# Attention on one core: even and odd heads of a group stacked in opposite halves of the partitions

## The edit

A stack now holds the even heads of its group from row 0 on and the odd heads from row 64 on, two heads side by side in each half. The middle index of the stacks is the group. Each load of a group takes four DMAs instead of two, each row of maxima two instead of one, and the maxima are kept in the order even heads, odd heads. The order in which PE, ScalarE and VectorE take the heads stays.

```diff
--- before.py
+++ after.py
@@ -983,8 +983,8 @@
         bvl = core.sbuf("bv_spread_lo", [P, KT, P], F32R, ctx)
         band = core.sbuf("band", [P, WIDE], F32, ctx)
 
-        qs = core.sbuf("q_stack", [P, KT, GH, TOKENS], F32R, ctx)
-        ks = core.sbuf("k_stack", [P, KT, GH, TOKENS], F32R, ctx)
+        qs = core.sbuf("q_stack", [P, GROUPS, GH // 2, TOKENS], F32R, ctx)
+        ks = core.sbuf("k_stack", [P, GROUPS, GH // 2, TOKENS], F32R, ctx)
         one_f = core.sbuf("one_f", [P, 1], F32, ctx)
         full = core.sbuf("qk_full", [P, 2, TOKENS], F32, ctx)
         qkh, qkl = (core.sbuf(n, [P, KT, 2, TOKENS], F32R, ctx) for n in ("qk_hi", "qk_lo"))
@@ -1038,12 +1038,15 @@
         x_done = s(name + "_x_updated")
         norm = Norm(core, name, tp)
         stats = Stats(core, name)
-        PER_LOAD, PER_WRITE = 16 * 2, 16 * 6
+        PER_LOAD, PER_WRITE, PER_ROW = 16 * 4, 16 * 6, 16 * 2
         first = lambda b: isinstance(b, int) and b == 0
 
-        def stack_rows(g, n):
-
-            return slice(64 * (g % 2), 64 * (g % 2) + n)
+        def stack_rows(i, n):
+
+            return slice(64 * (i % 2), 64 * (i % 2) + n)
+
+        def max_slot(i):
+            return 2 * (i % 2) + i // 2
 
         with nc.Block() as block:
 
@@ -1074,15 +1077,19 @@
                     hold(sp, turns)
                     if not first(b):
                         sp.wait_ge(s2_ready, (b - 1) * STEPS * GH + TILES * GH * (g + 1))
-                    heads = slice(GH * (g % 2), GH * (g % 2) + GH)
+                    first_head = GH * (g % 2)
                     for x, stack in enumerate((qs, ks)):
-                        sp.dma_start(as_f32(stack[stack_rows(g, STACK), m, :, :]),
-                                     scratch[m, x, :, :, heads, :]).then_inc(loaded[g], 16)
+                        for half in range(2):
+                            heads = slice(first_head + half, first_head + GH, 2)
+                            sp.dma_start(as_f32(stack[stack_rows(half, STACK), g, :, :]),
+                                         scratch[m, x, :, :, heads, :]).then_inc(loaded[g], 16)
 
                 def max_row(b, g):
                     sp.wait_ge(nmt_ready, b * GROUPS + g + 1)
-                    row = 64 * (g % 2) + STACK
-                    sp.dma_start(as_f32(qs[row:row + 1, g // 2, :, :]), as_f32(nmt[:, g % 2, :])).then_inc(rowed[g], 16)
+                    for half in range(2):
+                        row = 64 * half + STACK
+                        rows = slice(2 * TILES * half, 2 * TILES * (half + 1))
+                        sp.dma_start(as_f32(qs[row:row + 1, g, :, :]), as_f32(nmt[rows, g % 2, :])).then_inc(rowed[g], 16)
 
                 for m in range(KT):
                     write(0, m, 0, qkh_ready)
@@ -1211,14 +1218,14 @@
                         pe.wait_ge(full_ready, 2 * (KT * b + KT))
                     tokens(t, core.xh, core.xl, "v", v_ps)
 
-                def s1_unit(b, st, i):
-
-                    g, qt = st // TILES, st % TILES
-                    if qt == 0 and i == 0:
+                def s1_unit(b, st, p):
+
+                    g, qt, i = st // TILES, st % TILES, p
+                    if qt == 0 and p == 0:
                         pe.wait_ge(loaded[g], PER_LOAD * b + PER_LOAD)
-                    pe.wait_ge(max_done, (b * STEPS + st) * GH + i + 1)
-                    r = stack_rows(g, STACK)
-                    nc.tensor.matmul(s1p[i % 2][:, :], qs[r, g // 2, i, qt * P:(qt + 1) * P], ks[r, g // 2, i, :],
+                    pe.wait_ge(max_done, (b * STEPS + st) * GH + p + 1)
+                    r = stack_rows(i, STACK)
+                    nc.tensor.matmul(s1p[i % 2][:, :], qs[r, g, i // 2, qt * P:(qt + 1) * P], ks[r, g, i // 2, :],
                                      start=True, stop=True).then_inc(s1_ready, 1)
 
                 def s2_unit(b, st, i):
@@ -1227,10 +1234,10 @@
 
                     g, kt = st // TILES, st % TILES
                     if kt == 0 and i == 0:
-                        pe.wait_ge(rowed[g], 16 * b + 16)
+                        pe.wait_ge(rowed[g], PER_ROW * b + PER_ROW)
                     pe.wait_ge(exp_done, (b * STEPS + st) * GH + i + 1)
-                    r = stack_rows(g, 64)
-                    nc.tensor.matmul(s2p[i % 2][:, :], ks[r, g // 2, i, kt * P:(kt + 1) * P], qs[r, g // 2, i, :],
+                    r = stack_rows(i, 64)
+                    nc.tensor.matmul(s2p[i % 2][:, :], ks[r, g, i // 2, kt * P:(kt + 1) * P], qs[r, g, i // 2, :],
                                      start=True, stop=True).then_inc(s2_ready, 1)
 
                 def max_t(b, g):
@@ -1388,9 +1395,9 @@
                     if not (first(b) and g < 2):
 
                         if g >= 2:
-                            act.wait_ge(rowed[g - 2], 16 * b + 16)
+                            act.wait_ge(rowed[g - 2], PER_ROW * b + PER_ROW)
                         else:
-                            act.wait_ge(rowed[g + 2], 16 * b)
+                            act.wait_ge(rowed[g + 2], PER_ROW * b)
                     nc.scalar.copy(nmt[:, g % 2, :], mp[0:TILES * GH, 0:P]).then_inc(nmt_ready, 1)
 
                 def v_copy(b):
@@ -1471,10 +1478,11 @@
                     nc.vector.tensor_scalar(full[:, 0, :], tp[:, 0, :], bq[:, m:m + 1], SCALE, ALU.add,
                                             ALU.mult).then_inc(full_ready, 1)
 
-                def max_unit(b, st, i):
-                    g, qt = st // TILES, st % TILES
-                    dve.wait_ge(s1_ready, (b * STEPS + st) * GH + i + 1)
-                    nc.vector.tensor_reduce(nm[:, g % 2, i, qt:qt + 1], s1p[i % 2][:, :], AXIS_X, ALU.max,
+                def max_unit(b, st, p):
+                    g, qt, i = st // TILES, st % TILES, p
+                    dve.wait_ge(s1_ready, (b * STEPS + st) * GH + p + 1)
+                    slot = max_slot(i)
+                    nc.vector.tensor_reduce(nm[:, g % 2, slot, qt:qt + 1], s1p[i % 2][:, :], AXIS_X, ALU.max,
                                             negate=True).then_inc(max_done, 1)
 
                 def normalise_out(b, g):
```

## The program it belongs to

```python
q = x @ Wq.T + bq + ocr_bias
k = x @ Wk.T + bk
v = x @ Wv.T + bv
# 16 heads of 16 features
scores = jnp.einsum('bhsd,bhtd->bhst', q, k) / math.sqrt(HEAD_DIM)
scores = scores + _band_mask(S, scores.dtype)      # 0.1 where |s - t| <= 2
attn = jax.nn.softmax(scores, axis=-1)
out = jnp.einsum('bhst,bhtd->bhsd', attn, v)
out = out.transpose(0, 2, 1, 3).reshape(B, S, D_MODEL)
return out @ Wo.T + bo
```

## The kernel as it stood

| what | value |
| --- | --- |
| time, median of 3 runs | 4560.54 us (4506.11 to 4576.21) |
| profiled execution, its own time | 4503.82 us |
| span of the profiled execution | 4502.0 us |
| PE busy | 4111.0 us (91%) |
| DVE, ACT, POOL busy | 60%, 40%, 30% |
| mean granted clock of PE | 0.888 |
| 2000 to 2100 us, ahead of the attention stage | PE busy 94.56 of 100 us, clock 1.00 |
| 2600 to 2800 us, in the attention stage | PE busy 194.73 of 200 us, clock 0.72 |
| 3200 to 3400 us, in the attention stage | PE busy 192.34 of 200 us, clock 0.83 |
| 2820 to 2840 us, in the attention stage | clock 0.50 |
| 2870 to 2900 us, in the attention stage | clock 1.00 |
| q1, all data DMAs | 72192 packets, 130.65 MB, 12.2% |

### One profiled run, no edit

The page is one execution under the profiler, slowest core; times in us unless marked ns, Lnnn a source line. Parts: engine busy times, 40 slices in busy tenths (PEclk is TensorE's granted clock), DMA queues, the critical chain, the costliest instruction groups (busy, mean ns, idle before and its releaser), DMA issues. The chain is left out here.

```text
span 4502.0 us, 79942 instructions
## 1 busy us (share of the span) xinstructions
PE 4111.0 (91%) x27516; PEld 2969.7 (66%) x27516; DVE 2721.0 (60%) x5625; ACT 1792.8 (40%) x3205; POOL 1361.6 (30%) x1046
## 2 busy tenths in 40 slices
PE   6997888879998999997799999999999996999999
PEld 4886777768887888886344444444444445888888
DVE  5665777766665666665544564556566544666665
ACT  3443444434543333332343444445445443333333
POOL 2654222225662222223122222222222221222222
PEclk9998999999998999998665686879689768999999
DMA  3000000000001000000422222234222311000000
GB/s 94 0 0 13 1 0 0 0 1 1 0 2 34 0 0 0 0 0 16 99 58 51 62 63 56 56 71 89 57 63 65 75 29 36 15 9 14 9 14 15
DMA packets 72274, 131.72 MB, mean 29 GB/s; under 512 B 7777, under 2 KB 40945, under 8 KB 66049
## 3 DMA queue, kind: packets, MB, share of 16 engines
q1 hardware_dynamic: 72192, 130.65, 12.2%
HBM read 71.38 MB, written 58.72 MB: 29 GB/s over the span
## 5 line engine op out<-in xcount | busy, mean ns | idle before, releaser
L1477 DVE TENSOR_REDUCE neg_max_sb<-s_ps 128x1 f32<-128x512 f32 x1024 | 692.7, 688 | 715.6 <-PE s_ps L1221 710.9
L1384 ACT ACTIVATE prob_sb<-s_ps 128x512 f32<-128x512 f32 x1024 | 599.7, 599 | 821.3 <-PE s_ps L1233 812.3
L850 POOL TENSOR_TENSOR m_act_lo_sb<-m_act_sb,m_act_hi_sb 128x512 fp32r<-128x512 f32 x320 | 413.6, 1293 | 1043.1 <-ACT m_act_hi_sb L816 1043.1
L1233 PE MATMUL s_ps<-q_stack_sb,k_stack_sb 64*128 64x512 f32 x1024 | 581.6, 577 | 58.2 <-DMA q_stack_sb<-neg_max_t_sb 39.6
L1140 POOL TENSOR_TENSOR prob_sb<-prob_sb,band_sb 128x520 f32<-128x520 f32 (+1 forms) x256 | 285.0, 1113 | 1153.2 <-ACT prob_sb L1384 1153.1
L1233 PEld LDWEIGHTS s_ps<-q_stack_sb,k_stack_sb 64*128 64x128 f32 x1024 | 226.2, 224 | 535.1 <-issue 229.4
L806 ACT ACTIVATE m_silu_sb<-moe_h_ps 128x512 f32<-128x512 f32 x320 | 191.4, 598 | 967.5 <-PE moe_h_ps L761 967.5
L1221 PE MATMUL s_ps<-k_stack_sb,q_stack_sb 48*128 48x512 f32 x1024 | 528.2, 525 | 22.4 <-DMA k_stack_sb<-qk_scratch 12.4
L904 DVE TENSOR_TENSOR m_act_sb<-moe_h_ps,m_silu_sb 128x512 f32<-128x512 f32 x320 | 220.6, 689 | 502.4 <-ACT m_silu_sb L806 472.8
L529 POOL TENSOR_TENSOR f_sq_lo_sb<-f_sq_sb,f_sq_hi_sb 128x512 fp32r<-128x512 f32 x256 | 328.9, 1293 | 350.6 <-ACT f_sq_hi_sb L504 350.5
L916 DVE SCALAR_TENSOR_TENSOR x_resident_sb<-moe_y_ps,gates_sb,x_resident_sb 128x256 f32 (+1 forms) x1024 | 422.6, 474 | 0.5
(11 more groups left out here) (282 smaller groups left out, 8994.1 us busy)
## 6 DMA issues: line engine op xcount, KB each, us to landing
qk_scratch<-qk_hi_sb SPq DMA_DIRECT2D x128, 256.0 KB
q_stack_sb<-qk_scratch SPq DMA_DIRECT2D x64, 384.0 KB, 5.1
k_stack_sb<-qk_scratch SPq DMA_DIRECT2D x64, 384.0 KB, 7.0
qk_scratch<-qk_lo_sb SPq DMA_DIRECT2D x64, 256.0 KB
x_resident_sb<-x SPq DMA_DIRECT2D x4, 2048.0 KB, 17.9
out<-x_resident_sb SPq DMA_DIRECT2D x16, 512.0 KB, 2.9
moe_w_values_sb<-routed_w SPq DMA_DIRECT2D x12, 512.0 KB, 6.5
moe_w_values_sb<-shared_w SPq DMA_DIRECT2D x6, 256.0 KB, 5.2
```

What stands on the lines that cost most here:

```text
L850: nc.gpsimd.tensor_tensor(al[:, slot(e), :], act_f[:, e % 2, :], as_f32(ah[:, slot(e), :]), ALU.subtract).then_inc(low_ready, 1)
L1233: nc.tensor.matmul(s2p[i % 2][:, :], ks[r, g // 2, i, kt * P:(kt + 1) * P], qs[r, g // 2, i, :], start=True, stop=True).then_inc(s2_ready, 1)
L1384: nc.scalar.activation(prob[:, kt, i, :], s2p[i % 2][:, :], ACT.Exp).then_inc(exp_done, 1)
L1477: nc.vector.tensor_reduce(nm[:, g % 2, i, qt:qt + 1], s1p[i % 2][:, :], AXIS_X, ALU.max, negate=True).then_inc(max_done, 1)
```

## On the chip

Change in run time: +2.1%.

| | before | after |
| --- | --- | --- |
| median, 10 runs each | 4545.3 us (4470.24 to 4603.61) | 4635.7 us (4561.81 to 4686.72) |
| profiled execution, span | 4502.0 us | 4678.3 us |
| mean granted clock of PE | 0.888 | 0.838 |
| clock, 2600 to 2800 us | 0.72 | 0.54 |
| clock, 3200 to 3400 us | 0.83 | 0.57 |

The ratio is 1.0207, 95% interval 1.0116 to 1.0298: slower, and whether by more than 2% the interval leaves open. Intervals of ratios are taken over the undisturbed runs alone, so a ratio need not be the quotient of two medians. The profiled execution of before is a quick one of its kind and that of after a long one: they lie 176 us apart, the medians 90 us. So the two traces overstate the size of what they show.

The account below looks back on a forecast made before the run. The prediction took PE to bound the attention stage. From the median before, 4545.3 us, it set some 10 us of gain against 4 us more waiting for rows, and gave 4540 us, range 4450 to 4625 us.

Parts of the forecast that it names:

- 3.4 us per sequence at the lower clock: Steps 4 and 8, full of projections: eight overlaps of S2 and S1 lost, costing 3.4 us at the lower clock.
- a tenth more: PE's wait for the row of maxima, 39.6 us in all, grows by a tenth, 4 us, as the row comes in two.
- The count of junctions: Attention stage: 21 overlaps of S1 with the next head's S2 are left per sequence, against 16 overlapping pairs before.
- 1.3 us: Attention stage: net gain per sequence at the lower clock, 4.7 us gained in other steps against 3.4 us lost.
- The loads were rightly taken as free: Loads of the stacks: the same bytes in twice the DMAs, with no cost given for them.
- Half the stage at either clock: some 10 us: Attention stage: 21 us gained over 16 sequences at the lower clock, about nothing at the full one; half at each.
- The prediction's way to the slower side: Attention stage: gaps behind exp, max and rows lower the clock some 0.06, 100 us more, 4655 us; slower by over 2%: 0.18.

## Looking back

### Why the prediction was wrong

In this section S1 and S2 are the two score matmuls of a head on 48 and 64 rows, a step is four heads, a sequence is 16 steps counted from 0, and a pair is S2 of one head with the S1 that is issued right behind it.

The measured time, 4635.7 us, lies above the range of 4450 to 4625 us, and the change is slower by 2% (interval 1.2% to 3.0%), not the small gain that was forecast. **The main cause is the granted clock of PE in the attention stage, which no longer rises at steps 4 and 8.** The mean over the run fell from 0.888 to 0.838 in the profiled executions, and the share of the stage at the full clock from 52% to 21%.

1. **The overlaps that the change takes from steps 4 and 8 were what raised the clock.** Before, S2 and S1 ran at once there, in opposite halves, between full-size projections. The clock rose at step 4 or 5 in 7 of 13 sequences and at step 8 in 8; after, in none. With only these eight overlaps of a sequence put back into the new kernel it took 4433.5 us, 202 us less by the medians and some 140 us by the ratios to the kernel before, the mean clock was 0.903, and the clock rose at step 8 in all 13. The prediction saw the loss and priced it at 3.4 us per sequence at the lower clock, 54 us at most. The loss of these overlaps is enough for the whole slowdown: with them kept, the rest of the change stands at a ratio of 0.9894 (0.9729 to 1.006).

2. **The row of maxima in two DMAs makes the clock fall at step 12 on the old stacks; on the new ones its part is not shown.** The prediction counted "a tenth more" of the wait, 4 us; with all DMAs split in the kernel before, the wait did grow by 5.0 us. But that kernel took 4639.1 us against 4561.2 us. The row alone did it: 4651.9 against 4577.7 us, ratio 1.0224 (1.0144 to 1.0304), while the loads alone took 4541.1 us. A typical wait at step 12 went from 1.11 to 1.38 us, and the clock fell behind 7 of 7 such steps instead of 4 of 9. The kernel after hardly ever comes to step 12 at the full clock (once in 14 sequences of its trace, with a wait of 0.41 us), and all its waits for rows are 11.2 us, so this path is not what lowers its clock there. With one DMA for the row it took 4600.2 us, and the ratio went from 1.0207 to 1.0113; the intervals overlap.

3. **The overlaps across heads are a real gain,** worth about as much as point 1 costs. The new kernel with steps 4 and 8 restored (4433.5 us) and the old stacks with the same DMAs (4639.1 us) both overlap there; they differ in the 21 junctions across heads against eight pairs in steps 0 and 12. The difference is 206 us. No run took these overlaps away alone. So the new stacks at equal DMAs come out at about nothing (4635.7 and 4639.1 us, in two sets of runs), or about 1% slower by the kernel with one DMA per row.

The count of junctions held, but not what happens at one. The prediction let only S1 of a head overlap with S2 of the next, for 0.42 us; the trace has both S2 start together and then both S1, and the four take 1.15 us instead of 2.00. In only 11.7 of the 21 of a sequence do the two S2 start together; in the rest the second comes later. These two departures work against each other, so that the sum at a fixed clock came out near, in part by luck: three quarters of a sequence at the lower clock took 96.1 us with the old stacks and 96.7 us with the new, and the fourth, which the kernel after never ran at the lower clock in its trace, 31.3 us with the old ones and 28.5 to 28.8 us with new ones that had the pairs of steps 0 and 12 in opposite halves. That makes some 2 us net per sequence, an estimate, where 1.3 us was forecast. The loads were rightly taken as free, as far as their runs, spread over 150 us, can tell. The terms of the prediction add up to about 4555 us; the 4540 us that it gave had no term for the rest.

**The step that failed is "Half the stage at either clock: some 10 us".** It took the clock as given and summed durations. But the clock answers to what PE does, and 16 sequences repeat the answer: a sequence took 112.6 us on average after and 97.6 us before in the profiled executions, and by the medians, which lie 90 us apart, the difference is still 5.6 us per sequence the wrong way, against a forecast gain of 1.3 us at most.

The prediction's way to the slower side, 4655 us by a lower clock, came near the time, but for a reason that is only partly right. It blamed gaps behind exp, maximum and rows that let the clock fall longer. What was missing from it were the rises. Gaps behind rows count at step 12 on the old stacks. What those behind exp and maximum do stays open. In the trace of the kernel after the clock falls in step 0 in eight of 13 sequences, 2.1 us behind a wait of 0.52 us for exp; with the pairs of steps 0 and 12 in opposite halves it never fell there, and the full clock held for 34% of the time, yet the time was 4589.4 us, at a ratio of 1.0231. Such gaps did not keep the clock down where the rises were there: the kernels with the overlaps of steps 4 and 8, and of all steps, wait 44.5 and 46.4 us for exp against 35.3 us and hold a mean clock of 0.903 and 0.919.

A reader could have seen this ahead. In stretches of 5 us of the trace before, the clock rises from 0.50 at 2840 us and at 2865 us, each time inside or right behind step 4 or 8, the two steps where pairs overlap beside projections.

The Trainium skill, "TensorE: Matmul & The Clock Gate", section "What's actually happening", says that activity releases the throttle. In these traces a full busy share in the profile did not release it: in a run of the old stacks with the row of maxima in two DMAs PE was busy 33.00 of 33.00 us between the middles of steps 5 and 9, at a clock of 0.50. Its section "HAM oscillation — how this bites in real kernels" tells of waits for DMAs that drop the clock, in its example waits of about 3 to 5 us; the falls at step 12 agree in kind, but stand behind waits of 1.1 to 2.0 us, and the measurement decides. That two matmuls in different row groups run at once, as "Part 3: Packing small matmuls — row/col tiling" of the same page has it, agrees too: starts of 3314.36 and 3314.37 us.

### What to carry to other kernels

Where the granted clock of TensorE changes within the stage, a sum of durations is only half of a forecast: mark first where the clock rises and falls in the loop, and ask what the change takes away or adds just there. Count overlapping matmuls by where they lie, not only how many there are: 16 pairs became 21 junctions and the kernel got slower, while the eight overlaps beside the projections were worth 202 us by the medians. The new layout pays once the order of the heads fits it: with the heads of S1 swapped in pairs, so that S2 and S1 lie in opposite halves in every step, the kernel took 4305.7 us, 3.8% less than before. On a path where PE already waits for a small DMA, two in place of one can cost more than their own delay (74 us for 0.27 us a sequence on the old stacks); here one DMA into two partitions 64 apart does the same work.

### What the hardware showed that was not expected

- PE at a clock of 0.50 with a busy share of 100% for a whole quarter of a sequence (33.00 of 33.00 us, old stacks, rows split), and at 1.00 with 95% (18.22 of 19.10 us, new stacks with the overlaps of steps 4 and 8). Overlapping matmuls count as busy time once, and the clock told the two apart where the share did not.
- 0.27 us more of waiting for a row, in one step of 16, went with 74 us more in all (4577.7 to 4651.9 us, old stacks).
- Matmuls in opposite halves of the rows need not start in the order of the program. PE is given S2 and S1 of one head in one half, then S2 and S1 of the next in the other; the second S2 started with the first (0.01 us apart) and ahead of the S1 issued before it (0.59 us later), and all four took 1.15 us.
- The clock can lock into the loop: eight sequences in a row had the same length, 116 us, and the same rise in step 13. Sequences of the kernel before with the same wait of 1.11 us at step 12 went either way, and what decides there stays open.
